# A fused two-layer graph and expert kernel: coarser zeroing writes, constants loaded later, earlier normalised results, and a last sum shared between TensorE and VectorE

## The chip, the core and the metric

The kernel runs on one core of one Trainium2 chip, as one launch. The metric is the device time of that launch in microseconds (us). Engines are written as in the profile: PE is TensorE's matmul, PEld its weight load, DVE is VectorE, ACT is ScalarE, POOL is GpSimd, SP is SyncE, which issues most DMA transfers here.

## The reference, cut to what matters

There are 2048 rows (nodes) of 256 values, and an adjacency matrix of 2048 x 2048 with about one entry in 128 set and the rest zero. Four blocks are added to x one after the other, each fed by a layer norm:

```python
x = x + L0_gnn(layernorm(x), adj)
x = x + L0_ffn(layernorm(x))
x = x + L1_gnn(layernorm(x), adj, adj)
x = x + L1_ffn(layernorm(x))

def L0_gnn(cur, m):
    mask = (m > 0)
    head = mask / max(sqrt(sum(mask * mask, -1)), 1e-12)
    inc = m + head
    return inc @ cur / sum(inc, -1)

def L0_ffn(x):                       # 64 experts, the best 2 of a row
    top, idx = top_k(sigmoid(x @ gate_w.T), 2)
    top = 2.5 * top / sum(top)
    y = (silu(x_e @ w1[e]) * (x_e @ w3[e])) @ w2[e]
    shared = (silu(x @ sw1) * (x @ sw3)) @ sw2
    return shared + sum(top * y, over the two)

def L1_ffn(x):                       # 8 experts, the best 2 of a row
    top, idx = top_k(x @ Wg, 2)
    y = relu(x @ W1[e] + b1[e]) @ W2[e] + b2[e]
    y = (y - mean(y)) / sqrt(var(y) + 1e-5) * gamma[e] + beta[e]
    return sum(softmax(top) * y, over the two)
```

L1_gnn is an attention over the neighbours beside a second sum over them, each with a gate. Nothing of it is touched by the change.

## The kernel before, in words

All rows are cut into 16 tiles of 128, and each engine runs a program of its own that is written out by hand; semaphores join them. Loops are written with `sweep`: the first and last steps are unrolled, the middle ones are a hardware loop.

**First graph layer.** For tile t, SP loads the 128 adjacency rows into one of four buffers (w_sb in the trace, `adj4` in the code, `load_adj`, line 299). ACT makes a mask of them (`mask_adj`, lines 619 and 621), PE counts it with ones (`count`, line 1415), ACT takes a square root of the counts (line 613), DVE makes inc with two operations (`heads`, lines 891 and 896), and PE multiplies it by x with 16 products (`aggregate`, line 1434). ACT's program holds the mask of a later tile ahead of the square roots for an earlier one (line 626 is the one of the layer norm), and DVE's holds the heads of tile t ahead of the finishing of tile t - 2 (`finish_rows`, lines 905 to 913, `normalise_row0`, lines 922 and 925). PE then transposes the finished rows (line 1454), makes the logits of the router, and counts places within experts (`rank`, `carry`). POOL picks the experts (`pick`, lines 472 to 486, where it makes the count cnt) and scatters each row by an indirect DMA (line 497) into x0_dram, which has 96 places for each of 64 experts and an overflow region.

**SP's queue in this stretch.** x0_dram must be zero before the first scatter, in rows of 257 values (256 and a weight). `next_adj` (line 324) goes tile by tile: it waits until tile t's inc is done, issues the load of tile t + 4, and then, for the first three t, three zeroing issues (two the last time; eight in all) of eight experts each: `zero_rows`, line 316, which reads 96 partitions of a buffer of zeros. Behind the load of tile 7 it issues three loads of weights that the shared expert and the second graph layer need (line 332). Later steps issue one piece of zeros each for x1_dram (`zero_piece`, line 320), the memory of the second expert layer. Behind the sweep SP waits for a small tensor that DVE cuts out of a bias (b2), stores it, and loads the weights of eight experts, more zero pieces, and the rows of the first eight experts once all scatters are done (`load_x`, line 346). The tensors that DVE cuts and converts for later use are made in `small_weights` (lines 960 to 1001), seven small operations in step 5 of the aggregation.

**First expert layer.** For each of 64 experts PE transposes 96 rows (line 1570), makes both hidden products (line 1576), ACT the tanh (line 698), DVE the gate (line 1075), PE the product down (line 1595), and POOL scatters the results (line 525). SP reloads the rows and weights of expert t + 8 (`expert_loads0`, line 353) in the order in which it finds the buffers free. The shared expert's products (line 1511) run between.

**Second expert layer.** The 4096 pairs of row and expert fill 39 tiles of 128 (T1), sorted by expert. For tile t PE makes the hidden product (`hidden1`, line 1739), ACT the relu (`relu_h`), PE the product down (`down1`, lines 1750 and 1751), and then the result y is normalised: DVE's statistics (lines 1369 and 1377), ACT's square root (`sd_y`, line 821, three steps behind the relu), DVE's reciprocal and two scaling operations (lines 1360, 1364 and 1372, two steps behind the statistics), and POOL's scatter to pairs_dram (line 579). In the first steps of this loop the last tiles of the router are still under way on all engines: `rank` and `carry` of PE (lines 1473 to 1488), `choose` and `slots` of DVE, POOL's picks, the table of which expert a tile belongs to (`other_tiles`, line 1240) and the waits for gamma and beta.

**The end.** When enough scatters have landed, SP loads the first results of all rows (lows) and then the second ones (highs), in eight transfers each (line 429). DVE makes the weights of the two from the logits (`weigh1`, line 1266), and adds first lows, then highs, each scaled, to the rows xs: 2 x 16 operations (line 1401). ACT stores two row tiles at a time (line 860).

## Time and profile before

| what | us |
|---|---|
| median of 3 runs | 702.63 |
| lowest and highest of them | 702.08 and 703.57 |
| the profiled execution's own time | 703.41 |
| its span in the trace | 701.6 |
| its mean granted clock of TensorE | 0.979 |

The profile is of one execution on the chip. A page gives busy times, the span in 40 equal slices of 17.5 us and the costliest groups of instructions; the trace behind it can be asked for the chain of waits that ended last, a timeline of a stretch, the DMA issues and the busy times of any window. In a timeline row the bracket at the end says how long the engine was idle just before, and what ended that wait; "x16" is a run of 16 instructions. DMA figures are the mean share of 16 DMA engines and what they moved.

### The profile page before, as it was taken

How to read it: one execution, taken by the hardware profiler on the slowest of the kernel's cores; microseconds unless marked ns; L12 is line 12 of the kernel's file. 1: busy time of each engine (PE TensorE's matmuls, PEld its weight loads, DVE VectorE, ACT ScalarE, POOL GpSimd, SP SyncE). 2: the span in 40 equal slices, each digit the busy share in tenths (PEclk: the TensorE clock that was granted, in tenths of full speed). 3: DMA queues.
4: the chain of work that ended last, by engine and by line, in shares of the span. 5: the costliest groups of instructions: out<-in, count | busy, mean ns of one | idle time of the engine just before them, and what ended most of it. 6: DMA issues, size and time to landing. Idle time of an engine off the chain costs nothing.

```text
span 701.6 us, 15247 instructions
## 1 busy us (share of the span) xinstructions
PE 647.4 (92%) x3993; PEld 567.5 (81%) x3994; DVE 488.2 (70%) x1334; ACT 333.2 (47%) x698; POOL 331.7 (47%) x514
## 2 busy tenths in 40 slices
PE   3998999999999999979999999999999998899970
PEld 3877888888899999868888888888888887688860
DVE  5777888876554545567488778767787654666678
ACT  5945655512333333237634443444344437487860
POOL 2005688885465566600000355554475525655551
PEclk9999999999999999989999999999999999999995
DMA  9999988992699999482083122322223016443357
GB/s 338 239 306 344 320 260 274 395 383 73 185 329 311 289 303 309 140 287 74 2 300 119 61 77 83 128 83 83 76 83 127 23 38 202 123 124 113 89 172 244
DMA packets 61021, 131.66 MB, mean 188 GB/s; under 512 B 9283, under 2 KB 39255, under 8 KB 54566
## 3 DMA queue, kind: packets, MB, share of 16 engines
q1 hardware_dynamic: 48694, 107.88, 47.2%
q0 software_dynamic: 8016, 16.83, 6.7%
q10 hardware_dynamic: 4256, 6.29, 2.6%
q8 instruction: 24, 0.39, 0.2%
q14 instruction: 31, 0.25, 0.1%
HBM read 88.76 MB, written 45.22 MB: 191 GB/s over the span
## 4 chain that ended last, share of the span: by engine, by line
PE 69%; DVE 13%; issue 5%; POOL 4%; DMA 4%; SPq 3%; ACT 2%; ACTq 1%; DVEq 0%; POOLq 0%
PE bank L1681 14%; PE bank L1676 13%; PE bank L1576 8%; PE bank L1434 6%; PE bank L1595 4%; PE bank L1739 4%; PE bank L1750 3%; PE bank L1570 2%; DMA w_sb<-in_adjb 2%; PE banks L1511 2%; PE bank L1647 2%; PE bank L1649 2%; SPq L316 2%; DVE xs L1401 2%; POOL pick_k L483 2%
## 5 line engine op out<-in xcount | busy, mean ns | idle before, releaser
L472 POOL COPY mx<-mxr 128x2 f32 (+1 forms) x29 | 27.7, 955 | 221.5 <-DVE ixr L936 221.4
L1681 PE MATMUL bank<-rowsP,inc_buf 128*128 128x257 f32 x512 | 116.5, 380 | 0.0
L1676 PE MATMUL bank<-rowsQ,adj_buf 128*128 128x258 f32 x512 | 115.0, 382 | 0.0
L1434 PE MATMUL bank<-rowsP,inc_buf 128*128 128x257 f32 x480 | 110.6, 382 | 0.0
L1676 PEld LDWEIGHTS bank<-rowsQ,adj_buf 128*128 128x128 f32 x512 | 95.6, 189 | 13.8
L1681 PEld LDWEIGHTS bank<-rowsP,inc_buf 128*128 128x128 f32 x512 | 95.7, 190 | 13.5 <-issue 0.2
L1434 PEld LDWEIGHTS bank<-rowsP,inc_buf 128*128 128x128 f32 x480 | 88.8, 190 | 11.5
L497 POOL DMA_INDIRECT x_dram<-xio,slot x64 | 65.3, 1020 | 30.8 <-issue 22.2
L525 POOL DMA_INDIRECT pairs_dram<-slbc,idx_t x64 | 60.1, 940 | 41.0 <-DVE slbc L1084 26.7
L579 POOL DMA_INDIRECT pairs_dram<-slbc,idx_t x39 | 39.7, 1017 | 30.7 <-POOL idx_t L572 12.0
L762 ACT ACTIVATE negs<-negs 128x2048 f32<-128x2048 f32 x16 | 30.6, 1911 | 39.9 <-DVE negs L1281 39.9
L1075 DVE SCALAR_TENSOR_TENSOR av<-th,bank 128x96 f32<-128x96 f32 x64 | 16.2, 253 | 39.7 <-ACT th L698 39.7
L1739 PE MATMUL bank<-xT_t,wm 128*128 128x128 f32 x312 | 42.3, 279 | 0.9 <-ACT xT_t L817 0.7
L1739 PEld LDWEIGHTS bank<-xT_t,wm 128*128 128x128 f32 x312 | 38.1, 193 | 6.1 <-issue 1.8
L1288 DVE SCALAR_TENSOR_TENSOR inc_buf<-adj_buf,negs 128x2048 f32<-128x2048 f32 x16 | 36.6, 2288 | 3.4 <-ACT negs L762 3.0
L1281 DVE SCALAR_TENSOR_TENSOR negs<-negs 128x2048 f32<-128x2048 f32 x16 | 36.7, 2292 | 0.6
L633 ACT ACTIVATE xT_t<-bank 128x256 f32<-128x256 f32 x46 | 17.4, 379 | 41.2 <-PE bank L1454 41.2
L1279 DVE TENSOR_TENSOR negs<-slbc,rowsQ 128x2048 f32<-128x2048 f32 x16 | 36.5, 2282 | 0.1
L626 ACT ACTIVATE rsl<-mvl,eps_sb 128x1 f32<-128x1 f32 x32 | 9.4, 294 | 55.5 <-DVE mvl L907 55.5
L1750 PE MATMUL bank<-w_sb,g_t 128*128 x120 | 32.5, 395 | 3.3 <-DVE slbc L1372 3.2
L692 ACT ACTIVATE xT_t<-bank 128x192 f32<-128x192 f32 x64 | 21.0, 330 | 29.2 <-PE bank L1570 21.0
L1576 PE MATMUL bank<-xT_t,wm 128*128 128x96 f32 x256 | 33.9, 275 | 0.3 <-ACT xT_t L692 0.3
(256 smaller groups left out, 1393.5 us busy)
## 6 DMA issues: line engine op xcount, KB each, us to landing
adj_buf<-in_adjb SPq DMA_DIRECT2D x24, 1024.0 KB, 4.8
x_dram<-rowsQ SPq DMA_DIRECT2D x16, 1028.0 KB, 16.0
wm<-in_moe SPq DMA_DIRECT2D x32, 384.0 KB, 3.9
w_sb<-in_moe SPq DMA_DIRECT2D x32, 384.0 KB, 5.1
w_sb<-in_adjb SPq DMA_DIRECT2D x8, 1024.0 KB, 9.7
x_dram<-rowsQ SPq DMA_DIRECT2D x8, 771.0 KB, 15.3
xio<-x_dram SPq DMA_DIRECT2D x64, 96.4 KB, 4.6
adj_buf<-x_dram SPq DMA_DIRECT2D x39, 128.5 KB, 2.4
```

The lines of the kernel that those rows point to most:

```text
L497: pool.indirect_dma_start(out=(x0_dram, x1_dram)[layer], out_offset=bass.IndirectOffsetOnAxis(ap=slot4[:, r, k:k + 1], axis=0), in_=xio[:, ...
L525: pool.indirect_dma_start(out=pairs[0], out_offset=bass.IndirectOffsetOnAxis(ap=idx_t[0:M0, v, 0:1], axis=0), in_=y8[0:M0, v, :], in_offse ...
L579: pool.indirect_dma_start(out=pairs[1], out_offset=bass.IndirectOffsetOnAxis(ap=idx_t[:, v, 0:1], axis=0), in_=y8[:, v, :], in_offset=None ...
L1279: link(dve.tensor_tensor(v(negs[:, :]), slbc[:, bass.ds(t * P, P)].unsqueeze(1).to_broadcast([P, NT, P]), rowsQ[:, :, DA + 3:DA + 4].to_br ...
L1281: dve.scalar_tensor_tensor(out=negs[:, :], in0=negs[:, :], scalar=0.01, in1=negs[:, :], op0=ALU.mult, op1=ALU.min).then_inc(s["exponents_r ...
L1288: dve.scalar_tensor_tensor(out=inc_buf[:, half, :], in0=adj_buf[:, half, :], scalar=0.0, in1=negs[:, :], op0=ALU.not_equal, op1=ALU.mult). ...
L1434: last = pe.matmul(bank[2 + half][:, 0:D + 1], inc_buf[:, half, j * P:(j + 1) * P], rowsP[:, j, 0:D + 1], start=(j == 0), stop=(j == NT - 1))
L1576: last = pe.matmul(bank[2 + half][:, v * P:v * P + n], w[:, v * D + k * P:v * D + (k + 1) * P], xT_t[:, half, k, 0:n], start=(k == 0), sto ...
L1676: last = pe.matmul(bank[2 + half][:, 0:DA], adj_buf[:, half, j * P:(j + 1) * P], rowsQ[:, j, 0:DA], start=(j == 0), stop=(j == NT - 1))
L1681: last = pe.matmul(bank[half][:, 0:D + 1], inc_buf[:, half, j * P:(j + 1) * P], rowsP[:, j, 0:D + 1], start=(j == 0), stop=(j == NT - 1))
L1739: last = pe.matmul(bank[2 + half][:, c * P:(c + 1) * P], w1_t[:, half, k * H1 + c * P:k * H1 + (c + 1) * P], xT_t[:, half, k, :], start=(k ...
L1750: pe.matmul(y_banks[u][:, 0:D], g_t[:, half, k, :], w2_sb[:, bass.ds(e, 1), k * D:(k + 1) * D].rearrange("p a d -> p (a d)"), start=(k == ...
```

## The change

Zeroing x0_dram: an issue still covers eight experts, but its source is 12 partitions, each read eight times, with eight rows of 257 values in one piece of 8224 bytes, where it was 96 partitions with pieces of one row. The three loads of weights move from behind tile 7 of the adjacency to behind the last one. The store of the cut bias moves behind the first eight `load_x`, and `small_weights` from the aggregation to step 2 of the first expert layer. In the second expert layer, sd_y follows the relu by two steps where it was three, and DVE scales a result one step behind its statistics where it was two, after them in program order; `rank` and `carry` of the last tile move behind the next `rows_in`; the wait for gamma and beta moves one step ahead. At the end, `weigh1` is rewritten with six operations; for row tiles 8 to 15 PE copies xs into PSUM by an identity matrix (four products) and adds the lows by one product with a diagonal matrix each, which ACT makes of the weights; DVE then reads the sum from PSUM when it adds the highs. So 24 additions of DVE are left of 32.

The diff, without the list of semaphore names:

```diff
@@ -241,6 +241,8 @@
+        BY_PE = range(NT // 2, NT)
+        diag = wm[:, :, :].rearrange("p u n -> p (u n)")[:, 3 * U * D - 8 * P:3 * U * D].rearrange("p (t n) -> p t n", n=P)
         lows = xT[:, :, :].rearrange("p c n -> p (c n)").rearrange("p (t d) -> p t d", d=D)
@@ -283,12 +285,14 @@
         late_T = [xT[:, :, h * P:(h + 1) * P] for h in range(2)]
+        sums = [bank[b][:, h * D:(h + 1) * D] for b in (0, 2, 3, 7) for h in range(2)]
         y_banks = [bank[1], bank[4], bank[5], bank[6]]
         FULL = 16 * TOPK * (NT // U)
+        x0_blocks = x0_dram.rearrange("(e q r) d -> e q (r d)", e=E0, r=8)
         x0_tiled = x0_dram.rearrange("(e s) d -> e s d", e=E0)
@@ -313,8 +317,8 @@
             def zero_rows(b):
-                sp.dma_start(x0_tiled[8 * b:8 * b + 8, 0:M0, :].rearrange("e r d -> r e d"),
-                             zeros[0:M0, 0:8 * DX].rearrange("p (e d) -> p e d", e=8)).then_inc(s["x0_zeroed"], 16)
+                sp.dma_start(x0_blocks[8 * b:8 * b + 8, 0:M0 // 8, :].rearrange("e q n -> q e n"),
+                             zeros[0:M0 // 8, 0:8 * DX].unsqueeze(1).to_broadcast([M0 // 8, 8, 8 * DX])).then_inc(s["x0_zeroed"], 16)
@@ -327,15 +331,12 @@
                         zero_rows(b)
-                    if c == 3:
-                        for dst, src in ((sw13_sb[:, :, :], sw13), (sw2_sb[:, :, :], sw2), (wc_sb[:, :, 0:2 * D], wgnn)):
-                            sp.dma_start(dst, src).then_inc(s["late_in"], 16)
                 else:
             sweep(sp, next_adj, 0, 4, NT - 4, NT - 4, 4)
-            sp.wait_ge(s["b2_cut_ready"], 1)
-            sp.dma_start(b2_dram.rearrange("k (p c) -> p k c", p=P), b2_cut[:, :, :]).then_inc(s["b2_stored"], 16)
+            for dst, src in ((sw13_sb[:, :, :], sw13), (sw2_sb[:, :, :], sw2), (wc_sb[:, :, 0:2 * D], wgnn)):
+                sp.dma_start(dst, src).then_inc(s["late_in"], 16)
             for w in range(V):
@@ -349,6 +350,8 @@
                 load_x(v, v)
+            sp.wait_ge(s["b2_cut_ready"], 1)
+            sp.dma_start(b2_dram.rearrange("k (p c) -> p k c", p=P), b2_cut[:, :, :]).then_inc(s["b2_stored"], 16)
@@ -840,6 +843,7 @@
             copy_w1(3, 1, True)
+            sd_y(0, 0)
@@ -849,14 +853,17 @@
                     relu_h(t, c % 2, True)
-                if within(t - 3, T1):
-                    sd_y(t - 3, (c - 3) % U)
-            sweep(act, expert_step1, 3, NA - 1, NA - 1 + (T1 - NA) // V * V, T1 + 3, V)
+                if within(t - 2, T1):
+                    sd_y(t - 2, (c - 2) % U)
+            sweep(act, expert_step1, 3, NA - 1, NA - 1 + (T1 - NA) // V * V, T1 + 2, V)
             act.wait_ge(s["scores_ready"], 1)
             act.activation(ws[:, 1, :], ws[:, 0, :], ACT.Exp).then_inc(s["scores_exp_ready"], 1)
+            act.wait_ge(s["wts_ready"], 1)
+            for j, t in enumerate(BY_PE):
+                act.activation(diag[:, j, :], ident[:, :], ACT.Copy, scale=wts[:, 0, t:t + 1]).then_inc(s["diag_ready"], 1)
             for r in range(NT // 2):
-                act.wait_ge(s["x3_done"], 2 * NT + 2 * r + 2)
+                act.wait_ge(s["x3_done"], 2 * NT - len(BY_PE) + 2 * r + 2)
                 act.dma_start(out.rearrange("(r t p) d -> r p t d", t=2, p=P)[r], xs[:, 2 * r:2 * r + 2, :]).then_inc(s["out_done"], 16)
@@ -1008,8 +1015,6 @@
                 normalise_row0(t - 2, c - 2)
-                if c == 5:
-                    small_weights()
@@ -1086,6 +1091,8 @@
                     gate_h(t, c % 2, c >= 2)
+                if c == 2:
+                    small_weights()
                 if c == V + 2:
@@ -1265,14 +1272,13 @@
                 dve.wait_ge(s["scores_exp_ready"], 2)
-                link(dve.tensor_scalar(ws[:, 2, :], ws[:, 1, :], 1.0, None, ALU.add))
-                link(dve.reciprocal(wts[:, 0, :], ws[:, 2, :]))
-                dve.tensor_tensor(swapped[:, :], picks[:, :, 0], picks[:, :, 1], ALU.is_gt)
-                link(dve.tensor_tensor(wts[:, 1, :], wts[:, 0, :], ws[:, 1, :], ALU.mult))
-                link(dve.tensor_tensor(ws[:, 2, :], wts[:, 1, :], wts[:, 0, :], ALU.subtract))
-                link(dve.tensor_tensor(ws[:, 2, :], ws[:, 2, :], swapped[:, :], ALU.mult))
-                dve.tensor_tensor(wts[:, 0, :], wts[:, 0, :], ws[:, 2, :], ALU.add)
-                link(dve.tensor_tensor(wts[:, 1, :], wts[:, 1, :], ws[:, 2, :], ALU.subtract))
+                one, less = ws[:, 2, :], ws[:, 0, :]
+                dve.tensor_scalar(one, ws[:, 1, :], 1.0, None, ALU.add)
+                link(dve.scalar_tensor_tensor(out=less, in0=ws[:, 1, :], scalar=-1.0, in1=swapped[:, :], op0=ALU.add, op1=ALU.mult))
+                dve.reciprocal(ws[:, 3, :], one)
+                link(dve.scalar_tensor_tensor(out=wts[:, 1, :], in0=less, scalar=-1.0, in1=ws[:, 1, :], op0=ALU.mult, op1=ALU.add))
+                dve.scalar_tensor_tensor(out=wts[:, 0, :], in0=less, scalar=1.0, in1=ws[:, 3, :], op0=ALU.add, op1=ALU.mult)
+                link(dve.tensor_tensor(wts[:, 1, :], wts[:, 1, :], ws[:, 3, :], ALU.mult))
@@ -1353,36 +1359,37 @@
             def expert_step1(t, c, i):
-                u, w, v = c % U, (c - 2) % U, (c - 2) % V
-                if within(t - 2, T1):
-                    e = dve.value_load(et_row[0:1, bass.ds(t - 2, 1)], min_val=0, max_val=E1 - 1)
-                    dve.wait_ge(m[1]["sd_ready"], t - 1)
-                    dve.reciprocal(att[:, w, 1:2], att[:, w, 0:1]).then_inc(s["y_scaled"], 1)
-                    if c - 2 >= V:
-                        dve.wait_ge(y_out[v], 16 * (i + (c - 2) // V) + PAST)
-                    dve.scalar_tensor_tensor(out=y8[:, v, :], in0=y_banks[w][:, 0:D], scalar=mvl[:, w, 0:1], op0=ALU.subtract, op1=ALU.mult,
-                                             in1=gam_bc[:, bass.ds(e, 1), :].rearrange("p a d -> p (a d)")).then_inc(s["y_scaled"], 1)
+                u, w, v = c % U, (c - 1) % U, (c - 1) % V
                 if within(t, T1):
                     dve.bn_stats(st6l[:, c % 2, :], y_banks[u][:, 0:D]).then_inc(s["y_stats_done"], 1)
-                if within(t - 2, T1):
-                    dve.wait_ge(s["y_scaled"], 2 * t - 2)
-                    dve.scalar_tensor_tensor(out=y8[:, v, :], in0=y8[:, v, :], scalar=att[:, w, 1:2], op0=ALU.mult, op1=ALU.add,
-                                             in1=bet_bc[:, bass.ds(e, 1), :].rearrange("p a d -> p (a d)")).then_inc(m[1]["y_ready"], 1)
+                if within(t - 1, T1):
+                    e = dve.value_load(et_row[0:1, bass.ds(t - 1, 1)], min_val=0, max_val=E1 - 1)
+                    dve.wait_ge(m[1]["sd_ready"], t)
+                    dve.reciprocal(att[:, w, 1:2], att[:, w, 0:1]).then_inc(s["y_scaled"], 1)
+                    if c - 1 >= V:
+                        dve.wait_ge(y_out[v], 16 * (i + (c - 1) // V) + PAST)
+                    dve.scalar_tensor_tensor(out=y8[:, v, :], in0=y_banks[w][:, 0:D], scalar=mvl[:, w, 0:1], op0=ALU.subtract, op1=ALU.mult,
+                                             in1=gam_bc[:, bass.ds(e, 1), :].rearrange("p a d -> p (a d)")).then_inc(s["y_scaled"], 1)
                 if within(t, T1):
                     dve.bn_aggr(mvl[:, u, :], st6l[:, c % 2, :]).then_inc(m[1]["var_ready"], 1)
+                if within(t - 1, T1):
+                    dve.wait_ge(s["y_scaled"], 2 * t)
+                    dve.scalar_tensor_tensor(out=y8[:, v, :], in0=y8[:, v, :], scalar=att[:, w, 1:2], op0=ALU.mult, op1=ALU.add,
+                                             in1=bet_bc[:, bass.ds(e, 1), :].rearrange("p a d -> p (a d)")).then_inc(m[1]["y_ready"], 1)
             slots(last - 1, last - 1, 1)
+            dve.wait_ge(s["gamma_beta_b2_in"], 32)
             expert_step1(1, 1, 0)
             choose(last, last, 1)
-            dve.wait_ge(s["gamma_beta_b2_in"], 32)
             expert_step1(2, 2, 0)
             slots(last, last, 1)
+            dve.tensor_tensor(swapped[:, :], picks[:, :, 0], picks[:, :, 1], ALU.is_gt)
             dve.tensor_tensor(ws[:, 0, :], mx2[:, :, 1], mx2[:, :, 0], ALU.subtract).then_inc(s["scores_ready"], 1)
@@ -1390,16 +1397,25 @@
             dve.wait_ge(s["et_in"], 2)
-            sweep(dve, expert_step1, 7, NA + 2, NA + 2 + (T1 - NA - 2) // V * V, T1 + 2, V)
+            sweep(dve, expert_step1, 7, NA + 2, NA + 2 + (T1 - NA - 2) // V * V, T1 + 1, V)
             weigh1()
-            for k, place, signals in ((0, lows, back_in), (1, highs, wm_in)):
-                for t in range(NT):
-                    if t % 2 == 0:
-                        dve.wait_ge(signals[t // 2], (16 * (NT // V), PAST)[k] + 16)
-                    if k:
-                        dve.wait_ge(s["x3_done"], NT + t + 1)
-                    dve.scalar_tensor_tensor(out=xs[:, t, :], in0=place[:, t, :], scalar=wts[:, k, t:t + 1], in1=xs[:, t, :],
-                                             op0=ALU.mult, op1=ALU.add).then_inc(s["x3_done"], 1)
+            dve.sem_inc(s["wts_ready"], 1)
+            for t in range(BY_PE[0]):
+                if t % 2 == 0:
+                    dve.wait_ge(back_in[t // 2], 16 * (NT // V) + 16)
+                dve.scalar_tensor_tensor(out=xs[:, t, :], in0=lows[:, t, :], scalar=wts[:, 0, t:t + 1], in1=xs[:, t, :],
+                                         op0=ALU.mult, op1=ALU.add).then_inc(s["x3_done"], 1)
+            for t in range(NT):
+                if t % 2 == 0:
+                    dve.wait_ge(wm_in[t // 2], PAST + 16)
+                if t in BY_PE:
+                    dve.wait_ge(s["low_done"], (t - BY_PE[0]) // 2 * 2 + 2)
+                    so_far = sums[t - BY_PE[0]]
+                else:
+                    dve.wait_ge(s["x3_done"], NT + t + 1)
+                    so_far = xs[:, t, :]
+                dve.scalar_tensor_tensor(out=xs[:, t, :], in0=highs[:, t, :], scalar=wts[:, 1, t:t + 1], in1=so_far,
+                                         op0=ALU.mult, op1=ALU.add).then_inc(s["x3_done"], 1)
@@ -1769,14 +1785,14 @@
             down1(2, 2)
-            rank(last, last, 1)
             hidden1(4, 0, True)
             rows_in(5, 5, 0)
+            rank(last, last, 1)
             pe.wait_ge(s["max_ready"], 2 * NT)
             down1(3, 3)
-            carry(last, last, 1).then_inc(s["counts_done"], 1)
             hidden1(5, 1, True)
             rows_in(6, 6, 0)
+            carry(last, last, 1).then_inc(s["counts_done"], 1)
             down1(4, 0)
@@ -1794,6 +1810,15 @@
             sweep(pe, expert_step1, 8, NA - 1, NA - 1 + (T1 - NA) // V * V, T1 + 1, V)
+            pe.wait_ge(m[1]["x_ready"], T1)
+            pe.wait_ge(m[1]["g_ready"], 2 * T1)
+            for j, b in enumerate((0, 2, 3, 7)):
+                t = BY_PE[2 * j]
+                pe.matmul(bank[b][:, :], ident[:, :], xs[:, t:t + 2, :].rearrange("p t d -> p (t d)"), start=True, stop=True)
+            for j, t in enumerate(BY_PE):
+                pe.wait_ge(s["diag_ready"], j + 1)
+                pe.wait_ge(back_in[t // 2], 16 * (NT // V) + 16)
+                pe.matmul(sums[j], diag[:, j, :], lows[:, t, :], start=False, stop=True, skip_group_check=True).then_inc(s["low_done"], 1)
```

## Rows read from the trace of the kernel before

**Rows 1.** The page, PE and DMA busy tenths, slices of 17.5 us.

```profile
PE   3998999999999999979999999999999998899970
DMA  9999988992699999482083122322223016443357
```

**Rows 2.** The chain of waits up to 170 us: start, us, what.

```profile
45.18 17.02 DMA w_sb<-in_adjb
...
85.61 3.48 PE bank L1434 x16
...
155.35 3.48 PE bank L1434 x16
...
166.41 0.89 PE bank L1511 x8
```

**Rows 3.** The timeline, 44 to 70 us: start, us, engine, operation.

```profile
47.26 3.64 PE L1434 MATMUL bank<-rowsP,inc_buf 128*128 128x257 f32 x16
...
51.98 1.91 ACT L619 ACTIVATE mask<-w_sb 128x2048 bf16<-128x2048 f32 x1 [3.56 <-DMA w_sb<-in_adjb]
...
62.30 1.91 ACT L619 ACTIVATE mask<-w_sb 128x2048 bf16<-128x2048 f32 x1 [3.82 <-DMA w_sb<-in_adjb]
...
66.22 0.28 ACT L626 ACTIVATE rsl<-mvl,eps_sb 128x1 f32<-128x1 f32 x1
...
67.06 0.17 DVE L963 CAST b_cut<-b_flat 128x16 bf16<-128x16 f32 x1
...
67.29 0.41 PE L1454 MATMUL bank<-ident,xio 128*128 128x128 f32 x2 [1.47 <-DVE xio L925]
...
68.34 2.28 DVE L891 SCALAR_TENSOR_TENSOR inc_buf<-nrm,w_sb 128x2048 f32<-128x2048 f32 x1
```

**Rows 4.** The timeline, where the second expert layer begins.

```profile
596.91 0.18 PE L1487 MATMUL banks<-cnt,tri_b 128*128 128x8 bf16 x1 [1.71 <-POOL cnt L486]
...
607.52 1.80 PE L1750 MATMUL bank<-w_sb,g_t 128*128 x4 [2.80 <-DVE slbc L1372]
```

**Rows 5.** The timeline, the end.

```profile
679.33 0.27 PE L1751 MATMUL bank<-mask,ones_b 128*128 x1
...
682.76 0.48 DVE L1372 SCALAR_TENSOR_TENSOR slbc<-slbc,att,inc_buf 128x256 f32<-128x256 f32 x1
...
684.23 0.48 DVE L1372 SCALAR_TENSOR_TENSOR slbc<-slbc,att,inc_buf 128x256 f32<-128x256 f32 x1
...
685.38 3.94 SPq L429 DMA_DIRECT2D rowsQ<-pairs_dram  x8
...
686.13 6.42 DVE L1401 SCALAR_TENSOR_TENSOR xs<-xT,wts,xs 128x256 f32<-128x256 f32 x16
...
692.47 6.42 DVE L1401 SCALAR_TENSOR_TENSOR xs<-rowsQ,wts,xs 128x256 f32<-128x256 f32 x16
```

**Rows 6.** DMA issues: count, KB each, median us to landing.

```profile
x_dram<-rowsQ SPq DMA_DIRECT2D x8, 771.0 KB, 15.3
...
xio<-x_dram SPq DMA_DIRECT2D x64, 96.4 KB, 4.6
...
rowsQ<-pairs_dram SPq DMA_DIRECT2D x8, 256.0 KB, 5.5
```

**Rows 7.** Windows: us, PE, PEld, DVE, ACT, POOL busy, clock, DMA, GB/s.

```profile
27.00:36.00 9.00, 9.00 (x69) 8.14 (x70) 5.08 (x4) 7.66 (x6) 0.00 (x0) 1.00 1.11 248
60.00:80.00 20.00, 18.43 (x117) 15.62 (x117) 16.13 (x40) 12.67 (x16) 11.66 (x15) 1.00 1.00 378
591.00:592.00 1.00, 0.99 (x8) 0.70 (x7) 0.53 (x5) 0.76 (x3) 0.94 (x1) 1.00 0.26 107
```

**Rows 8.** The timeline, experts 2 and 3 of the first expert layer.

```profile
186.83 0.25 DVE L1075 SCALAR_TENSOR_TENSOR av<-th,bank 128x96 f32<-128x96 f32 x1 [0.62 <-ACT th L698]
...
187.84 0.60 PE L1595 MATMUL bank<-wm,g_t 128*96 128x256 f32 x2
...
192.93 1.05 PE L1576 MATMUL bank<-xT_t,wm 128*128 128x96 f32 x8
```

More of the change, by code:

```diff
@@ L257, in build @@
         bank += [banks67[:, 0:512], banks67[:, 512:1024]]
-        names = """b2_in b2_cut_ready b2_stored b2_rows_zero b2_rows_in sign_ready ln0_done y_scaled y_stats_done late_in inc_half_ready nb0_ready ln0_act_done
+        names = """b2_in b2_cut_ready b2_stored b2_rows_zero b2_rows_in sign_ready ln0_done y_scaled y_stats_done wts_ready diag_ready low_done late_in inc_half_ready nb0_ready ln0_act_done
             zeros_ready x0_zeroed const_in consts mask_ready count_done nrm_ready head_ready inc_ready prod_done x1_done vector_link pool_link
```

## The prediction

> **What bounds the kernel now.** I read the slices of the page first: PE is full nearly everywhere, except in the first slice, where the expert layers begin and in the last two [rows 1]. So time can be won or lost only where PE waits, and I looked for those places in the chain of waits and then in the timeline.
>
> Three of them are touched. **First, the start.** The DMA slices stand near nine tenths while PE waits [rows 1]. The chain leaves PE at one adjacency tile that took 17.02 us to land, behind zeroing issues of line 316 [rows 2]. ACT waits twice for such tiles, 3.56 us at 51.98 and 3.82 us at 62.30; the second wait runs on through ACT's square root at 66.22 into the transposes of PE at 67.29, which sat idle 1.47 us for it [rows 3]. Later PE takes a step every (155.35 - 85.61) / 8 = 8.72 us without a break [rows 2]; from 47.26 [rows 3] to 85.61, four steps, it took 38.35 us, 3.5 us more than 4 x 8.72. That is all that faster transfers can give here.
>
> **Second, the start of the second expert layer**: PE waits 1.71 us for POOL's count and 2.80 us for a finished result of DVE (line 1372) [rows 4]. **Third, the end**: PE finishes at 679.6, DVE its last result at 684.7, its weights at 686.1, and then 32 additions of line 1401 follow one another at 0.40 us (6.42 us for 16), the last ending at 698.9; the stores behind it end the span [rows 5].
>
> **The change, part by part. Zeros.** A zeroing issue keeps its bytes (771 KB) [rows 6], but its source shrinks from 96 partitions to 12, each read eight times. SP's queue is served in order, so what an issue costs now can be read off: between the two landings that end ACT's waits (51.98 and 62.30, 10.32 us) lie two zeroing issues and one 1 MB tile. At the 378 GB/s that the full queue reached with large pieces [rows 7], the tile is 2.8 us, so an issue is (10.32 - 2.8) / 2 = 3.8 us. Eight of them lie ahead of tile 7.
>
> What an issue costs afterwards no row shows: every large transfer of this trace spans 96 or 128 partitions. Bounds by rows: 378 GB/s from 128 partitions is 23.6 GB/s for each of 16 DMA engines. If the 12 rows are dealt out one to an engine, 12 engines carry them: 789.5 KB (771 x 1024 bytes) / 283 GB/s = 2.8 us. If neighbouring partitions stay together as in a full transfer, 8 to an engine, two engines carry them: 789.5 / 47 = 16.7 us. No row is nearer to either end, so I take the middle of the two times, 9.75 us, and keep both ends. By it tile 7 lands 8 x (9.75 - 3.8) = 47.6 us later. Nothing covers that: ACT's program has mask 7 ahead of the square roots for step 5, and PE already waits at that point now [rows 3]. So **+47.6 us**. POOL's wait for all zeros, with its first scatter and the next picks behind it, ends before tile 7 lands and adds nothing.
>
> The Trainium skill (SBUF — State Buffer, section "Door 1: The DMA port swizzle") says that a transfer's rate goes with how many of 16 SBUF ports its partitions reach, 27.2 GB/s each. By its table 12 neighbouring partitions reach three: an estimated 9.7 us an issue and the total of this forecast, against that of the first rival if partitions did not matter. No row of before shows such a transfer, so the trace neither agrees nor disagrees yet.
>
> **Weights later.** Three issues (1.28 MB, 3.4 us at 378 GB/s) leave the place behind tile 7 and go behind the last tile, ahead of eight expert weights and eight zero pieces. They are first needed by the shared products at 166.41 [rows 2]; in that slice, the tenth, the queue has run nearly empty [rows 1]. Cost nothing; if that cover went, 3.4 us.
>
> **Small weights.** Seven DVE operations leave the chain between 67.06 and 68.34 [rows 3]: -1.3 us. They come back behind the gate of expert 2; the next gate starts at 186.83 and feeds the product at 187.84 [rows 8]. 1.3 us in a gap of some 0.8 us: about +0.5 us, once (0 to 1.3). SP now waits there for the cut biases, with the reloads of x and weights behind it. The first reload, now free to go with the first eight, goes only after that gate, at about 187, while PE wants expert 8 at 192.93 [rows 8]. A reload of x took a median of 4.6 us [rows 6]: covered by a little over 1 us; without cover, 1 to 2 us more.
>
> **Rank and carry later, gamma's wait sooner.** Two products move ahead of the rank and can fill PE's 1.71 us [rows 4], but the last choice now stands behind a whole scaled result, two operations of 0.48 us [rows 5] and a small one, so POOL's count comes about 1.1 us later. Net 0, bounds -1.5 to +1. Gamma and beta have landed when DVE gets there: the DMA share is down to 0.26 from 591 on [rows 7].
>
> **Results one step sooner.** The result for which PE waited 2.80 us [rows 4] is now finished before the block that makes the tile table, not behind it: **-2.8 us**. What is late next is the table itself; if PE waits for it, half of this is left (-1.4). In the steady loop PE sets the step, and nothing is gained. In the drain one step of latency falls, as long as the last two results lie apart (682.76 to 684.23): -1.5 us [rows 5]. The weights take six operations instead of eight and fewer waits: -0.4 of their 1.4 us (684.7 to 686.1).
>
> **PE adds eight lower tiles.** DVE loses 8 x 0.40 = -3.2 us [rows 5]. PE's four copies and eight products and ACT's eight diagonals (about 0.3 us each, estimated from the 0.28 us of the small activation in [rows 3], so 2.4 us behind the weights) lie beside DVE's eight remaining lower and first eight higher additions (6.4 us): free with some 3 us to spare. The higher rows must keep up: SP issues them at 685.38 [rows 5], when the last scatter needed has landed, which comes a step sooner now, and they land 5.5 us after issue [rows 6]. If the first does take 5.5 us, 1.8 us of the gain goes. End together **-5.1 us**, bounds -3.3 and -5.5.
>
> **Sum**, against the profiled execution's 703.41 us: 703.4 + 47.6 - 1.3 + 0.5 - 2.8 - 5.1 = 742.3. The median of the runs shown is 0.8 us below that execution: **741.5 us**.
>
> **Rivals.** *The narrow source costs nothing (faster).* If 12 engines each take a row, an issue is 2.8 us, tile 7 lands 8 us sooner, both ACT waits go and PE runs at its 8.72 us from step 3: -3.5 (the 1.3 us lies within it). Then 703.4 - 3.5 + 0.5 - 2.8 - 5.1 - 0.8 = 691.7 us. For it: large pieces reach 378 GB/s where the stretch full of zeroing issues reached 248 [rows 7]. Against it: those pieces came from 128 partitions. It decides from an issue under 4.9 us, where 8 x (z - 3.8) equals the 8.7 us won elsewhere (z is the time of an issue).
>
> *In between (no change)*: z from 4.7 to 5.1 us, 702.6 us.
>
> *Two engines only*: z = 16.7 us, +103 us, 797 us. For it: neighbouring partitions go together in a full transfer if the rows are cut evenly; against it: nothing forces the same cut on 12 rows.
>
> *The end does not deliver*: the higher rows or the diagonals come late and DVE waits for them between its additions; end -3.3, and 743.3 or 693.5 us. The change would then not do what it says: PE adds, but nobody waits less.
>
> **Chances.** The bracket for z is 2.8 to 16.7 us; 85% of it lies above 4.9. I give its low end more than its share, since the transfers shown do fill the engines. Slower 0.62, faster 0.34, within 0.2% (1.4 us, about what a measurement of this kernel can tell from no change) 0.04. The likeliest case's own range is 725 to 752 (z from 7.7 to 11.1); the range over both cases reaches from the faster one to there: 690 to 752.
>
> **What would show it.** Right: ACT's masks waiting tens of us for adjacency tiles, zeroing issues that land about 10 us apart, few GB/s from 22 to 105 us, and PE's step 5 starting near 115 instead of 67.5. Wrong: tile 7 landing near 55 and PE at 8.72 us from step 3. For the rest: no 2.8 us wait of PE for a result; 24 DVE additions in 9.6 us at the end in place of 32 in 12.8; the last result some 3.5 us behind PE's last product, not 5.1. If PE waits for the reload of expert 8 or 9, the moved wait of SP was costed too low.

## The result, and the profile after

The changed kernel takes 751.04 us (749.30 to 752.56, 5 runs) against 703.47 us; the ratio is 1.068, 95% interval 1.066 to 1.070. The forecast was 741.5 us with a range of 690 to 752, so the time lies at its upper edge. The profiled execution took 749.30 us with a span of 747.5 us, 45.9 us more than the span of before, and all readings below are of it.

The page, 40 slices of 18.7 us:

```profile
PE   3946058999999999999799999999999999889993
...
PEclk9986578999999999999899999999999999999998
DMA  9778787889934999993704422122223202544437
GB/s 339 155 120 127 120 176 266 254 257 379 411 144 113 342 335 313 302 311 106 244 27 176 171 105 72 70 95 104 84 72 126 84 14 78 190 131 116 123 125 266
```

The hole is in the third to sixth slices, 37 to 112 us: PE 4, 6, 0 and 5 tenths busy, 120 to 176 GB/s, and yet seven to eight tenths of DMA time busy. Many engines are at work and little moves. The timeline of ACT (start, us, operation, the wait before it) names what PE lacks:

```profile
57.51 1.91 ACT L622 ACTIVATE mask<-adj_buf 128x2048 bf16<-128x2048 f32 x1 [17.57 <-DMA adj_buf<-in_adjb]
...
89.00 1.91 ACT L622 ACTIVATE mask<-w_sb 128x2048 bf16<-128x2048 f32 x1 [24.91 <-DMA w_sb<-in_adjb]
...
110.37 1.91 ACT L622 ACTIVATE mask<-w_sb 128x2048 bf16<-128x2048 f32 x1 [14.62 <-DMA w_sb<-in_adjb]
```

These are the masks of tiles 5, 6 and 7. The last stood at 62.30 before [rows 3] and is 48.07 us later. Between 57.51 and 89.00 lie three zeroing issues and a tile: (31.49 - 2.8) / 3 = 9.6 us an issue; between 89.00 and 110.37 two and a tile: (21.37 - 2.8) / 2 = 9.3 us, where an issue took 3.8 us before. That is 789.5 KB / 9.4 us = 84 GB/s. Eight issues at 9.4 in place of 3.8 us would make 44.8 us; by the same sums the other 3.3 us were lost at the first three issues, ahead of tile 5, where no pair of waits brackets an issue. Windows of the same kernel (columns as in [rows 7]), the first between the masks of tiles 5 and 6, two behind the last wait, one at the end:

```profile
57.50:89.00 31.50, 11.53 (x55) 9.48 (x55) 7.39 (x16) 5.12 (x7) 1.48 (x5) 0.66 0.78 118
116.00:121.00 5.00, 5.00 (x19) 4.01 (x18) 4.69 (x5) 4.67 (x5) 1.45 (x1) 0.69 0.78 294
121.00:126.00 5.00, 5.00 (x41) 4.51 (x40) 1.80 (x11) 0.46 (x2) 1.32 (x5) 1.00 0.94 262
734.00:746.00 12.00, 2.62 (x13) 1.96 (x11) 8.52 (x21) 0.89 (x4) 0.00 (x0) 0.76 1.00 341
```

The DMA share of 0.78 is near 12 / 16, as if as many engines as partitions were busy, each slowly. The Trainium skill (DMA: Bandwidth & Descriptors, section "Why a DMA increments its semaphore by 16 and not by 1") gives a transfer the largest number of engines, up to 16, that divides the slowest dimension of both sides, which is 12 here; the share agrees.

The second window shows a cost behind the wait: PE is busy throughout and gets 0.69 of its clock. Its timeline:

```profile
115.36 0.66 PE L1470 MATMUL bank<-ident,xio 128*128 128x128 f32 x2 [10.25 <-DVE xio L932]
115.81 5.27 PE L1450 MATMUL bank<-rowsP,inc_buf 128*128 128x257 f32 x16
...
122.31 3.72 PE L1450 MATMUL bank<-rowsP,inc_buf 128*128 128x257 f32 x16
```

After 10.25 us idle, 16 products took 5.27 us, the next 16 took 3.72, and 3.64 at 47.26 before [rows 3]: 1.6 us.

Where the second expert layer begins, and at the end (PE, ACT, DVE and SP in order of time):

```profile
648.25 0.18 PE L1503 MATMUL banks<-cnt,tri_b 128*128 128x8 bf16 x1 [1.44 <-POOL cnt L489]
...
657.93 0.29 ACT L824 ACTIVATE att<-mvl,eps_sb 128x1 f32<-128x1 f32 x1 [2.97 <-DVE mvl L1379]
...
659.82 1.16 PE L1755 MATMUL bank<-xT_t,wm 128*128 128x128 f32 x8 [2.40 <-ACT xT_t L820]
...
727.69 0.27 PE L1767 MATMUL bank<-mask,ones_b 128*128 x1
...
732.52 3.25 DVE L1406 SCALAR_TENSOR_TENSOR xs<-xT,wts,xs 128x256 f32<-128x256 f32 x8 [0.16 <-DVE wts L1281]
732.68 3.95 SPq L432 DMA_DIRECT2D rowsQ<-pairs_dram  x8
...
742.36 0.87 DVE L1417 SCALAR_TENSOR_TENSOR xs<-rowsQ,wts,banks 128x256 f32<-128x256 f32 x2 [0.38 <-DMA rowsQ<-pairs_dram]
```

PE's wait of 2.80 us for a finished result [rows 4] is gone, and a wait of 2.40 us for ACT stands in its place: ACT holds the copy that PE wants behind sd_y, and sd_y waits for a statistic that DVE makes behind the tile table. From PE's last product (727.96) to the end are 19.5 us, against 22.0 before [rows 5]. DVE's last addition ends at 743.23, waiting for highs (rowsQ) on the way, and the stores take 4.3 us more, not 2.7: the last window shows all DMA time of that stretch busy.

From the two traces, the difference of 45.9 us: +48.1 to step 5's transposes (115.36 against 67.29), +1.6 to the first transposes of the expert layer (230.01 against 180.38), +0.8 in that layer, nothing in the graph layer, -2.1 in the second expert layer up to PE's last product, -2.5 at the end.

### The profile page after: what moved, and what is told of

Read it like the earlier page. It is cut to its first block, busy times and chain, and to the rows that moved or that the text cites. A ratio compares the mean times of both kernels' runs of the same rounds, so it can differ in the third digit from the quotient of the medians.

```text
span 747.5 us, 15303 instructions
## 1 busy us (share of the span) xinstructions
PE 659.8 (88%) x4017; PEld 575.5 (77%) x4018; DVE 491.8 (66%) x1325; ACT 335.0 (45%) x706; POOL 332.7 (45%) x514
## 3 DMA queue, kind: packets, MB, share of 16 engines
q1 hardware_dynamic: 43286, 107.88, 48.1%
## 4 chain that ended last, share of the span: by engine, by line
PE 68%; DVE 9%; DMA 9%; issue 4%; ACT 3%; POOL 3%; another core or an unknown queue 2%; SPq 1%; DVEq 0%; ACTq 0%; POOLq 0%
PE bank L1697 13%; PE bank L1692 12%; PE bank L1450 7%; PE bank L1592 7%; DMA w_sb<-in_adjb 6%; PE bank L1755 4%; PE bank L1611 4%; PE bank L1766 3%; PE bank L1586 2%; PE banks L1527 2%; PE bank L1663 2%; PE bank L1665 2%; PE bank L1470 1%; DVE negs L1287 1%
## 5 line engine op out<-in xcount | busy, mean ns | idle before, releaser
L1450 PE MATMUL bank<-rowsP,inc_buf 128*128 128x257 f32 x480 | 116.8, 397 | 0.0
L1697 PE MATMUL bank<-rowsP,inc_buf 128*128 128x257 f32 x512 | 116.5, 380 | 0.0
L1697 PEld LDWEIGHTS bank<-rowsP,inc_buf 128*128 128x128 f32 x512 | 95.7, 189 | 13.6 <-issue 0.2
L1450 PEld LDWEIGHTS bank<-rowsP,inc_buf 128*128 128x128 f32 x480 | 93.3, 200 | 13.4
L500 POOL DMA_INDIRECT x_dram<-xio,slot x64 | 67.4, 1053 | 58.7 <-DMA x_dram<-rowsQ 34.8
L1470 PE MATMUL bank<-ident,xio 128*128 128x128 f32 x96 | 20.1, 294 | 52.5 <-DVE xio L932 48.0
L1470 PEld LDWEIGHTS bank<-ident,xio 128*128 128x128 f32 x96 | 12.9, 149 | 60.0 <-issue 36.1
L929 DVE RECIPROCAL rsl<-rsl 128x1 f32<-128x1 f32 x16 | 2.4, 150 | 50.5 <-ACT rsl L629 50.5
```

The lines of the kernel that those rows point to most:

```text
L500: pool.indirect_dma_start(out=(x0_dram, x1_dram)[layer], out_offset=bass.IndirectOffsetOnAxis(ap=slot4[:, r, k:k + 1], axis=0), in_=xio[:, ...
L1450: last = pe.matmul(bank[2 + half][:, 0:D + 1], inc_buf[:, half, j * P:(j + 1) * P], rowsP[:, j, 0:D + 1], start=(j == 0), stop=(j == NT - 1))
L1470: last = pe.transpose(bank[4 + half][:, c * P:(c + 1) * P], rows[:, c * P:(c + 1) * P], ident[:, :])
L1697: last = pe.matmul(bank[half][:, 0:D + 1], inc_buf[:, half, j * P:(j + 1) * P], rowsP[:, j, 0:D + 1], start=(j == 0), stop=(j == NT - 1))
```

## The experiments

Each kernel stands against runs of the kernel before on the same chip (medians 703.5 to 705.8 us there, so ratios are compared).

| run | us | ratio, 95% interval |
|---|---|---|
| changed kernel | 751.04 | 1.068, 1.066 to 1.070 |
| e1 before, new zeros alone | 753.87 | 1.070, 1.068 to 1.073 |
| e2 changed, old zeros | 703.71 | 0.998, 0.997 to 1.000 |
| e3 changed, 64 partitions | 699.33 | 0.993, 0.990 to 0.995 |
| e4 changed, 12 spread partitions | 698.63 | 0.991, 0.989 to 0.993 |
| e11 changed, 24 neighbours | 709.70 | 1.006, 1.004 to 1.007 |
| e5 = e4, old end | 697.45 | 0.989, 0.988 to 0.991 |
| e6 = e4, small_weights back | 698.58 | 0.990, 0.989 to 0.992 |
| e7 = e4, sd_y behind the copies | 697.21 | 0.989, 0.987 to 0.990 |
| e8 = e4, old lag | 699.01 | 0.991, 0.990 to 0.993 |
| e10 = e4, old rank and carry | 700.56 | 0.992, 0.990 to 0.995 |
| e12 = e4, weights at the old place | 698.47 | 0.990, 0.987 to 0.992 |
| e9 = e5, e6 and e7 in one | 696.85 | 0.987, 0.985 to 0.989 |

**The zeros and the rest.** e1 puts only the new `zero_rows` into the kernel before; e2 takes only that out of the changed one.

> The kernel before with the new zeroing issues alone. If the zeros are the whole loss, tile 7 lands near 110 us as in the changed kernel, step 5 of PE starts 48 us later than before and its first products run slowly for some 1.6 us more: about 703.5 + 48 + 1.6 = 753 us, 2 us above the changed kernel, whose other parts then give some 2 to 4 us back. If the other parts of the change carry some of the loss, this is under 750 us.

> The changed kernel with the zeroing issues of before. By the terms of the prediction the other parts give 1.3 - 0.5 + 2.8 + 5.1 = 8.7 us: about 694.8 us. By the trace of the changed kernel they give less, 2.1 us where the second expert layer begins and 2.5 us at the end, and take about 1 us in the first expert layer: about 700 us. If a part of the loss is theirs, it is above 703.5 us.

e1 loses 48.7 us, no less than the whole change (47.6). Everything else together is worth 1.4 us in e2 (0.2 to 2.3), not 8.7, though e2's profile also waited 3.96 us for a tile and so started PE's step 5 3 us later than the profile of before, with the same zeros; its later stretches show the gains of the changed kernel.

**What makes the zeros slow.** Four sources for the same zeros:

```diff
-zeros[0:M0 // 8, 0:8 * DX].unsqueeze(1).to_broadcast([M0 // 8, 8, 8 * DX])      # 12 neighbours
+zeros[0:100:9, 0:8 * DX].unsqueeze(1).to_broadcast([M0 // 8, 8, 8 * DX])        # e4: every ninth
+zeros[0:M0 // 4, 0:4 * DX].unsqueeze(1).to_broadcast([M0 // 4, 8, 4 * DX])      # e11: 24 neighbours
-    x0_blocks[8 * b:8 * b + 8, 0:M0 // 8, :].rearrange("e q n -> q e n")
+    x0_tiled[:, 8 * b:8 * b + 8, :].rearrange("e r d -> e (r d)"), zeros[0:127:2, 0:8 * DX]   # e3, b to 12
```

> The changed kernel with zeros in pieces of 8224 bytes from 64 partitions, every second one, 12 issues of 514 KB in place of 8 of 771 KB. If the number of partitions sets the rate, an issue takes about 1.5 us, no adjacency tile is waited for, PE's step 5 starts near 64 us, and the time is about 3.5 us under that of the old zeros: some 696.5 us. If pieces of 8224 bytes are what is slow, the zeros take as long as in the changed kernel, about 9.5 us for 771 KB: 750 us.

> The changed kernel, 12 partitions read eight times each as there, but every ninth one in place of neighbours. If neighbouring partitions share a way out and that is the limit, the 12 DMA engines in use run at the 24 GB/s each of the full queue, an issue takes about 2.8 us, and the time is that of the 64 partitions, some 697 us. If reading a row eight times over, or having 12 rows at all, is the limit, an issue still takes about 9.5 us: 751 us. The Trainium skill (SBUF - State Buffer, section Door 1: The DMA port swizzle) maps these 12 partitions to 12 different ports, and the 12 neighbours to three: by it the first.

> The changed kernel with 24 neighbouring partitions, each read eight times in pieces of 4112 bytes, in place of 12 with 8224. If the rate goes with how many groups of neighbours the source reaches, it doubles: an issue takes about 4.8 us (half of 9.5), tile 7 lands near 26 + 8 x 4.8 + 3 x 2.8 = 73 us in place of 110, PE's step 5 starts near 78, and the time is 751 - 37 - 1.6 = 712 us. If only the number of DMA engines in use counted (12 in both cases), nothing changes: 751 us. If any second group frees the transfer, it is that of 12 spread partitions: 699 us.

e4 keeps 12 rows, eight reads of each and the pieces, and moves only the partitions apart. In its timeline ACT's masks of tiles 6 and 7 wait for nothing, and the window in which its zeroing issues run moves 333 GB/s, where the window of the changed kernel above moved 118:

```profile
48.47 1.91 ACT L622 ACTIVATE mask<-w_sb 128x2048 bf16<-128x2048 f32 x1
...
57.18 1.91 ACT L622 ACTIVATE mask<-w_sb 128x2048 bf16<-128x2048 f32 x1
```

```profile
24.00:44.00 20.00, 18.28 (x141) 15.91 (x140) 14.60 (x15) 16.04 (x17) 0.00 (x0) 1.00 0.86 333
```

In e11, with twice as many neighbours, an issue takes (16.23 - 2.8) / 3 = 4.5 and (11.00 - 2.8) / 2 = 4.1 us, about half of 9.4:

```profile
42.85 1.91 ACT L622 ACTIVATE mask<-adj_buf 128x2048 bf16<-128x2048 f32 x1 [2.97 <-DMA adj_buf<-in_adjb]
59.08 1.91 ACT L622 ACTIVATE mask<-w_sb 128x2048 bf16<-128x2048 f32 x1 [9.89 <-DMA w_sb<-in_adjb]
70.08 1.91 ACT L622 ACTIVATE mask<-w_sb 128x2048 bf16<-128x2048 f32 x1 [4.25 <-DMA w_sb<-in_adjb]
```

So neither the repeated reads, nor the piece, nor the number of rows is the limit, but that the rows are neighbours: twice as many take about half as long, and 12 that lie apart are not waited for at all, as if neighbours shared a way out of the memory. The Trainium skill (SBUF — State Buffer, section "Door 1: The DMA port swizzle") counts three ports for the 12 neighbours, six for the 24 and twelve for the spread ones: at its 27.2 GB/s a port that would be an estimated 9.7, 4.8 and 2.4 us an issue. The trace agrees with the first (9.3 to 9.6) and nearly with the second (4.1 to 4.5); of the third e4 shows only that nothing waits.

**The end.** e5 takes PE and ACT out of the additions and gives DVE all 32:

```diff
-for j, t in enumerate(BY_PE): act.activation(diag[:, j, :], ident[:, :], ACT.Copy, scale=wts[:, 0, t:t + 1])
-    pe.matmul(sums[j], diag[:, j, :], lows[:, t, :], start=False, stop=True)
-for t in range(BY_PE[0]):
+for t in range(NT):
```

> The kernel with 12 spread partitions (median 698.6 us), with the end of before: DVE makes all 32 additions, PE and ACT none. If DVE's additions set the end, as the prediction costed them, it is 3.2 us longer: about 701.8 us. If the transfers of the highs and the stores set it (385 GB/s from the first high to the last store in the trace of the changed kernel), the additions only move into waits: DVE's last addition ends some 2 us later, the stores behind it land sooner, and the span from PE's last result to the end grows by 1 us at most: 699 us.

It is not slower; the intervals of e4 and e5 overlap. The end of e4 and then of e5 (DVE's additions, and SP's issue of the highs):

```profile
681.12 3.26 DVE L1406 SCALAR_TENSOR_TENSOR xs<-xT,wts,xs 128x256 f32<-128x256 f32 x8 [0.16 <-DVE wts L1281]
681.75 3.95 SPq L432 DMA_DIRECT2D rowsQ<-pairs_dram  x8
...
692.11 0.87 DVE L1417 SCALAR_TENSOR_TENSOR xs<-rowsQ,wts,banks 128x256 f32<-128x256 f32 x2 [0.38 <-DMA rowsQ<-pairs_dram]
```

```profile
680.01 6.45 DVE L1405 SCALAR_TENSOR_TENSOR xs<-xT,wts,xs 128x256 f32<-128x256 f32 x16
680.61 3.95 SPq L432 DMA_DIRECT2D rowsQ<-pairs_dram  x8
...
686.38 6.41 DVE L1405 SCALAR_TENSOR_TENSOR xs<-rowsQ,wts,xs 128x256 f32<-128x256 f32 x16
```

With eight additions fewer DVE needs 11.9 us for them in e4, 12.8 us in e5, because it waits for highs; and the span ends 4.4 us behind the last in e4 (697.4), 2.8 us in e5 (695.6). From the issue of the highs to the end are 14.8 us in the changed kernel, 15.7 in e4, 15.0 in e5: 4 MB of highs and stores at some 341 GB/s are 12.3 us, and the first landing and the last store lie around them. The highs start with the last scatter that they need, whoever adds.

**The second expert layer.** e7 moves sd_y, e8 puts back the old lag on DVE and ACT, e10 the old places of rank and carry:

```diff
 copy_w1(t + 1, ...); copy_x1(t + 1, ...)
+if c > 3 and within(t - 3, T1): sd_y(t - 3, (c - 3) % U)    # e7
 relu_h(t, c % 2, True)
-if within(t - 2, T1): sd_y(t - 2, (c - 2) % U)
@@
+rank(last, last, 1)                                         # e10, and carry likewise
 hidden1(4, 0, True); rows_in(5, 5, 0)
-rank(last, last, 1)
```

> The kernel with 12 spread partitions (698.6 us); in ACT's program sd_y stands behind the two copies of the next step, so that PE's next product no longer waits for ACT while ACT waits for DVE's table. If that order is what took the place of the 2.80 us wait, PE's wait of 2.35 us at the first product behind the table goes and the time falls by about 2 us: 696.5 us. If the next result is late by itself, PE waits a few instructions later instead: 698 to 698.6 us.

> The kernel with 12 spread partitions (698.6 us), with results normalised two steps behind as before (ACT's sd_y three). By the prediction 2.8 us come back where the second expert layer begins and 1.5 us in the drain: 702.9 us. By the traces 1.9 us (7.39 in place of 5.47 us between the products around the table) and 1.5 us: 702 us. If the end is set by transfers whose start does not depend on the last result, the drain's 1.5 us do not show: 700.5 us.

> The kernel with 12 spread partitions (698.6 us), PE's rank and carry back at their old places. By the prediction nothing changes (net 0, bounds -1.5 to 1): 698.6 us. By the run with the old lag, which kept the new places and took 2.7 us less than before from the last transposes to PE's last product, this order is the part of the change that gains there: 1 to 2.7 us back, 699.6 to 701.3 us.

I read these from the layer's last transposes of 128 rows to PE's last product, which leaves out what went before: 90.3 us before and in e1; 88.2 in the changed kernel, 88.4 to 89.8 in e2 to e5 and e12, 90.5 in e6 and 91.3 in e11, all with the order of the changed kernel; 86.5 in e7 and 88.1 in e9; 87.7 in e8; 89.9 in e10. The eight profiles of one order lie 3 us apart, and the traces show one cause. DVE's next statistics, ahead of the last choice, now stand behind the moved wait for gamma and beta. In ten of the twelve profiles with that move the landing of beta (in_beta) ends DVE's wait there, the longest of 2.82 us in e6 and 3.00 us in e11; in the changed kernel PE ends it, after 1.09 us. The changed kernel, then e6:

```profile
643.30 0.43 DVE L1366 BATCH_NORM_STATS2 st6l<-bank 128x6 f32<-128x256 f32 x1 [1.09 <-PE bank L1767]
```

```profile
592.62 0.43 DVE L1366 BATCH_NORM_STATS2 st6l<-bank 128x6 f32<-128x256 f32 x1 [2.82 <-DMA inc_buf<-in_beta]
```

PE in e8, e10 and e7:

```profile
595.82 0.18 PE L1502 MATMUL banks<-cnt,tri_b 128*128 128x8 bf16 x1 [0.60 <-POOL cnt L489]
...
605.26 1.13 PE L1765 MATMUL bank<-w_sb,g_t 128*128 x4 [2.07 <-DVE slbc L1377]
```

```profile
595.12 0.19 PE L1503 MATMUL banks<-cnt,tri_b 128*128 128x8 bf16 x1 [2.85 <-POOL cnt L489]
...
608.48 1.16 PE L1755 MATMUL bank<-xT_t,wm 128*128 128x128 f32 x8 [0.94 <-ACT xT_t L820]
```

```profile
604.80 0.82 PE L1710 MATMUL banks<-ident,et_cols 128*1 128x128 f32 x6 [0.61 <-DVE et_cols L1265]
...
607.50 1.12 PE L1766 MATMUL banks<-w_sb,g_t 128*128 x4 [0.58 <-ACT g_t L813]
```

e8 has rank's later place without the sooner results, and gains 2.7 us against before, 0.7 of them because its four products behind the 2.07 us took 1.13 us, where those behind 2.80 us took 1.80 [rows 4]; e10 has the sooner results without the later rank, and gains 0.4 us, no less than some profiles with both. So the moved products gain by themselves, and the sooner results take most of that back in this layer. One reason is POOL's count: PE's product that needs it starts 7.6 us behind the last transposes before, in e1 and in e8, and 8.5 to 10.6 us with the sooner results, because the last choice stands behind a scaled result and, in the late cases, the wait for beta. e7 shows another: sd_y, one step sooner, stands ahead of the copies that PE wants; behind them it lets PE go on, 2.3 us sooner than in e4. In the drain the sooner results let the highs start some 5 us behind PE's last product, not 5.8 [rows 5], but there the later sd_y of e7 takes 0.5 us. e8 and e10 have a single profile each, and the timings of e4, e7, e8 and e10 do not tell them apart: the shares of rank and lag in the time stay open to that extent.

**The small moves.** e6 puts small_weights back, e12 the three loads of weights.

> The kernel with 12 spread partitions (698.6 us), small_weights back in step 5 of the aggregation. By the prediction it costs 1.3 us there and gives 0.5 us back in the first expert layer: 699.4 us. By the traces it gives 0.8 us back there (114.1 in place of 114.9 us from the first transposes of 96 rows to the wait at the second half of the shared products), and in the aggregation, where PE waits for no tile now, it costs less than the 0.9 us between the changed kernel and the one with the zeros alone: 698 to 698.7 us.

> The kernel with 12 spread partitions (698.6 us), the three loads of weights back behind tile 7. By the prediction they cost nothing in either place: 698.6 us. If the 3.4 us that they take in the queue showed, tile 8 would be late and PE's step 6 would start up to 3 us later: up to 701.6 us.

Neither move can be seen in the time. What small_weights costs behind the gate of expert 2 shows in the changed kernel, where DVE runs from a cast to the next copy without a pause; from the first transposes of 96 rows to the shared products it took 114.86 us, e1 with the old place 114.06. Of the 0.8 us, 0.2 lie at the gates that come late, in every profile with the new place; 0.5 lie where PE waits for the rows of expert 10, whose reload SP issues behind its wait for the cut bias. The second part is 0.6 us in e12, and nothing in e2 and e4. DVE and then PE in the changed kernel, and PE in e1:

```profile
235.43 0.17 DVE L970 CAST b_cut<-b_flat 128x16 bf16<-128x16 f32 x1
...
236.69 0.41 DVE L1089 COPY slbc<-bank 96x256 f32<-96x256 f32 x1
```

```profile
230.01 0.52 PE L1586 MATMUL bank<-ident,xio 96*128 96x96 f32 x4 [0.56 <-issue]
...
244.61 0.39 PE L1586 MATMUL bank<-ident,xio 96*128 96x96 f32 x2 [0.35 <-DMA xio<-x_dram]
...
344.87 3.81 PE L1527 MATMUL banks<-xT,sw_sb 128*128 128x128 f32 x32 [0.81 <-DVE slbc L1089]
```

```profile
230.83 0.52 PE L1571 MATMUL bank<-ident,xio 96*128 96x96 f32 x4 [0.56 <-issue]
...
344.89 3.81 PE L1512 MATMUL banks<-xT,sw_sb 128*128 128x128 f32 x32 [0.81 <-DVE slbc L1085]
```

**The best of it.** e9 is e5 with the edits of e6 and e7.

> The kernel with 12 spread partitions (698.6 us) and what the runs before this one favour: DVE makes all additions at the end, sd_y behind the next copies, small_weights back in the aggregation. The traces give 2.3 us behind the table, 0.7 us in the first expert layer, and at the end DVE's 32 additions of 12.8 us behind weights that come 0.6 us later: some 2.5 us less, 696 us. If the three undo each other (the end is set by the transfers, and these start with the last scatter, which sd_y's later place delays), 697.5 us.

It is 1.3% faster than the kernel before, but cannot be told from e5 or e7: of the 2.3 us that e7 won, PE's wait for POOL's count took 1.2 back in its profile (2.77 in place of 1.58 us); beta landed late there too.

## Why the prediction was right or wrong

**Right: the zeros, their size and who pays.** The step "+47.6 us" measured 48.1 us, at the place named. But 9.75 us an issue was the middle of two bounds with no row near either, and its closeness to the 9.4 us that runs now show is luck by that reasoning; the sentence on the ports gave the same figure for a reason, and e4 and e11 bear that reason out. The first rival held that 12 engines would take a row each: the share of 0.78 agrees with that, and it was no help, as 12 rows cost nothing that shows only where they lie apart (e4).

**Left out: PE's clock behind the waits.** The sum let PE go on at its old pace once tile 7 was there. It got 0.69 of its clock at first, and the first 16 products took 1.6 us more. In e1, with small_weights at its old place, PE needs 20.0 us from step 5's transposes to the same point two steps on, before 17.9: +2.1 us in all.

**Mis-sized: small weights.** Forecast -1.3 and +0.5. For the same two steps the changed kernel took 0.9 us less than e1; but at the last tile of the aggregation PE waits some 0.4 us longer wherever small_weights has moved (1.00 us in the changed kernel, 0.62 before and in e1, e6 and e9; why is not shown), and the first expert layer took +0.8. Nothing is left, as e6 says. The cover of a little over 1 us for the reloads held for expert 8 and failed two experts later.

**Wrong in its cause: the second expert layer.** The steps "results one step sooner: -2.8" and "rank and carry: net 0" came to -2.1 together, and to between -2.1 and +0.9 over the eight profiles of this order. Rank and carry without the sooner results gave -2.7 (e8, one profile), outside the bounds given. The question "what is late next" was asked of DVE's table; the answer stood in ACT's program, where sd_y moved ahead of copies, and nobody asked what is queued behind it. And "gamma and beta have landed when DVE gets there" was wrong, though not in the changed kernel's own profile: DVE waited for beta, up to 3.00 us (e11).

**Wrong: "PE adds eight lower tiles, -3.2 us".** The end gave 2.5 us of 5.1, below the bound of 3.3. The drain and the weights came as forecast: the additions start 4.6 us behind PE's last product, not 6.5. The additions themselves ended only 2.1 us sooner relative to their start, and the stores gave 1.6 of that back. The rival "the end does not deliver" saw the highs come late, but only once, at the first; in fact 4 MB of transfers behind the last scatter are as long as the 32 additions were, so that removing eight of these moved the wait to the highs and the stores, and by e5 the step gives nothing that can be seen in the time.

**Right: the loads of weights** cost nothing (e12).

The terms add up: of the 7.0 us between the sum of 742.3 and the profile's 749.3, the aggregation takes 3.3 (about 0.5 of the zeros, 2.1 of the clock, 0.8 of small weights), the first expert layer 0.3, the second 0.7 and the end 2.6. The forecast's other 2.5 us are the profiled execution, which lies 1.7 us below the median here and lay 0.8 above it before.

## What to carry to other kernels

Large pieces alone do not make a transfer fast; it matters where the partitions lie that it reads. Where a narrow source is read many times, choose its partitions far apart, and the pieces are then a gain (e4 takes 5.1 us less than e2 with the old zeros). When work is moved between engines at the end of a kernel, work out first how long the transfers behind the same event take; and when an operation moves to an earlier step, list what stands behind it on its own engine. A wait that moves to an earlier step can begin to bind: look in several profiles at when what it waits for lands.

## What the runs showed of the hardware

Zeroing issues that read 12 neighbouring partitions moved some 84 GB/s (9.3 to 9.6 us each), and with 24 neighbours took about half as long (4.1 to 4.5 us); with 12 rows nine partitions apart (e4) all queues together moved 333 GB/s from 24 to 44 us, and no mask waited for a tile. PE's granted clock fell where it stood idle: a mean of 0.66 between 57.5 and 89 us, and 0.69 in the first 5 us of full work behind a wait of 10.25 us, 1.00 in the next five; a share of full speed below 1.00 here is time at 1.2 GHz in place of 2.4.
